# Causal softmax from one set of scores in 32-row fp32 tiles, with transposed probabilities

## The edit

S is computed once, by fp32 matmuls with 32 rows of contraction, one for each head, in four row ranges of the array, from Q and K that are turned once per batch row (no split, no stack). A fill is one or two row tiles of all four heads, one head to a ring bank; the mask and the scale are applied as the row peak is read, and the masked scores are written back in place. The exponentials are taken straight from these banks, with the peak as bias and the row sum as a second output. The probabilities are turned in 128x128 blocks, four heads to a PSUM bank, and copied by ScalarE (six blocks of a group) or VectorE (four). The inverse row sums, 16 columns, are widened by GpSimd, turned, and multiplied into the product with V. The causal selects of GpSimd and the product with ones go. The pieces of gate and up are interleaved with blocks, and one V projection more stands ahead of the first group.

The diff, cut to its core (longer runs of removed lines, which stand in the kernel above, are left out):

```diff
-        ring = [bank(f"ring{j}") for j in range(4)]
-        o_bank, sum_bank = bank("o_bank"), bank("sum_bank")
+        ring = ctx.enter_context(nc.psum_tensor("ring", [P, 4, 512], F32))
+        o_bank, pt = bank("o_bank"), bank("pt")
...
+        FILLS = ((3,), (2, 0), (1,))
+        POFF = (896, 1024, 512, 0)
+        SOFTMAX_N = NT * GH
+        BLOCKS = ((0, 3), (1, 3), (2, 3), (3, 3), (0, 2), (1, 2), (2, 2), (0, 0), (0, 1), (1, 1))
+        BY_DVE = ((2, 3), (3, 3), (1, 2), (0, 0))
+        BY_ACT = tuple(b for b in BLOCKS if b not in BY_DVE)
+        IN_EA = ((1, 3), (3, 3))
+        def fill_blocks(fill):
+            col = 0
+            for t in FILLS[fill]:
+                yield t, col, P * (t + 1)
+                col += P * (t + 1)
+        def exps_through(fill):
+            return GH * sum(len(f) for f in FILLS[:fill + 1])
...
+        def quad_released(i, *name):
+            last = {}
+            for h in sorted(range(GH), key=lambda h: released(0, *name, h)[1]):
+                s, value = released(i, *name, h)
+                last[s.name] = s, value
+            return list(last.values())
...
-                def causal(g, pair):
-                    pool.wait_ge(exp_done, START + EXPS * (2 * NG * i + 2 * g + pair + 1))
+                def widen(g):
+                    pool.wait_ge(inv_ready, START + NG * i + g + 1)
                     take_wait()
...
+                    nc.gpsimd.tensor_copy(inv_wide[:], inv[:].unsqueeze(3).to_broadcast([P, NT, GH, HD]))\
+                        .then_inc(wide_ready, 1)
...
+                def exps(g, fill, heads):
+                    for h in heads:
+                        act.wait_ge(s_read, START + len(FILLS) * GH * (NG * i + g) + GH * fill + h + 1)
+                        for t, col, width in fill_blocks(fill):
+                            nc.scalar.activation(prob[:, h, POFF[t]:POFF[t] + width], ring[:, h, col:col + width], ACT.Exp,
+                                                 scale=-1.0, bias=bias[:, t, h:h + 1],
+                                                 accum_out=total[:, t, h:h + 1]).then_inc(exp_done, 1)
+                def block_out(g, kt, qt):
+                    act.wait_ge(block_full, START + len(BLOCKS) * (NG * i + g) + BLOCKS.index((kt, qt)) + 1)
+                    nc.scalar.activation(block_of(probT, kt, qt), block_bank(kt, qt), ACT.Copy).then_inc(block_by_act, 1)
+                def rows_out(g):
+                    act.wait_ge(rows_full, START + NG * i + g + 1)
+                    nc.scalar.activation(inv_rows[:], pt[:], ACT.Copy).then_inc(rows_in, 1)
...
+                def peaks(g, fill):
+                    dve.wait_ge(*full(i, "s", g, fill, GH - 1))
+                    n = len(FILLS) * g + fill
+                    nc.vector.memset(idle[:, n:n + 1], 0.0)
                     for h in range(GH):
...
+                        for t, col, width in fill_blocks(fill):
+                            part = ring[:, h, col:col + width]
                             last = nc.vector.tensor_tensor_reduce(
-                                out=part, in0=part, in1=mask[:, S - width:S], scale=1.0, scalar=-3e38,
-                                op0=ALU.add, op1=ALU.max, accum_out=peak[:, t, 2 * pair + hh:2 * pair + hh + 1])
+                                out=part, in0=part, in1=mask[:, S - width:S], scale=-SCALE, scalar=3e38,
+                                op0=ALU.add, op1=ALU.min, accum_out=bias[:, t, h:h + 1])
                         last.then_inc(s_read, 1)
-                def heads_out(g):
-                    dve.wait_ge(sum_done, START + NG * i + g + 1)
-                    nc.vector.reciprocal(t1[:], sum_bank[:]).then_inc(o_inv, 1)
+                def block_out(g, kt, qt):
+                    dve.wait_ge(block_full, START + len(BLOCKS) * (NG * i + g) + BLOCKS.index((kt, qt)) + 1)
+                    nc.vector.tensor_copy(block_of(probT, kt, qt), block_bank(kt, qt)).then_inc(block_by_dve, 1)
+                def inverse(g):
+                    dve.wait_ge(exp_done, START + SOFTMAX_N * (NG * i + g + 1))
+                    nc.vector.reciprocal(inv[:], total[:]).then_inc(inv_ready, 1)
+                def heads_scaled(g):
+                    dve.wait_ge(rows_in, START + NG * i + g + 1)
                     dve.wait_ge(pv_done, START + NG * i + g + 1)
-                    dve.wait_ge(o_inv, START + NG * i + g + 1)
-                    nc.vector.tensor_tensor(t2[:], o_bank[:], t1[:], ALU.mult).then_inc(o_ready, 1)
+                    nc.vector.tensor_tensor(t2[:], o_bank[:], inv_rows[:], ALU.mult).then_inc(o_ready, 1)
...
+                    if g:
+                        block_out(g - 1, 0, 1)
+                        exps(g, 0, range(1))
+                        expert_turned(i, g)
+                        exps(g, 0, range(1, 2))
+                        block_out(g - 1, 1, 1)
+                        exps(g, 0, range(2, GH))
+                        rows_out(g - 1)
+                    else:
+                        exps(g, 0, range(GH))
+                        value(2)
+                    exps(g, 1, range(2))
+                    if g == 0:
+                        value(3)
+                    block_out(g, 0, 3)
+                    exps(g, 1, range(2, 3))
+                    block_out(g, 1, 3)
+                    exps(g, 1, range(3, GH))
                     if next_pair:
                         expert_rows(i, g + 1)
-                    exps(g, 0)
-                    if g < NG - 1:
-                        split(g + 1)
+                    exps(g, 2, range(GH))
+                    block_out(g, 0, 2)
                     if g:
                         heads_out(g - 1)
+                    block_out(g, 2, 2)
                     if next_pair:
                         expert_tanh(i, g + 1)
...
+                block_out(NG - 1, 0, 1)
+                if more:
+                    expert_turned(i, PAIRS)
+                block_out(NG - 1, 1, 1)
+                rows_out(NG - 1)
                 heads_out(NG - 1)
...
                 for g in range(NG):
...
+                    if g:
+                        inverse(g - 1)
+                    peaks(g, 0)
+                    if g:
                         expert_out(g)
-                    dve.wait_ge(*full(i, "shift", g))
-                    for h in (2, 3):
-                        nc.vector.tensor_copy(stacks[0][SPLIT:SHIFT, h], bank_of("shift", g)[HD * h:HD * h + 2, :])\
-                            .then_inc(shift_in[1], 1)
+                    peaks(g, 1)
+                    block_out(g, 2, 3)
+                    block_out(g, 3, 3)
+                    peaks(g, 2)
                     if g:
-                        heads_out(g - 1)
-                    if g < NG - 1:
-                        split(g + 1)
+                        heads_scaled(g - 1)
+                    block_out(g, 1, 2)
+                    if g:
+                        heads_low(g - 1)
+                    block_out(g, 0, 0)
                     if g + 1 < PAIRS or more:
                         expert_gate(i, g + 1)
-                    if g < NG - 1:
-                        stack(g + 1)
-                heads_out(NG - 1)
+                inverse(NG - 1)
+                heads_scaled(NG - 1)
+                heads_low(NG - 1)
...
+                    pe.wait_ge(qk_ready, START + 2 * NT * i + n + 1)
+                    for g in range(NG):
+                        last = nc.tensor.transpose(b[:, g * P:(g + 1) * P], qk[:, n % 2, g * P:(g + 1) * P], ident[:])
+                    last.then_inc(ring_full, 1)
+                def scores(g, fill):
+                    for s, value in quad_released(i, "s", g, fill):
+                        pe.wait_ge(s, value)
+                    banks = [bank_of("s", g, fill, h) for h in range(GH)]
+                    if g == 0 and fill == 0:
+                        pe.wait_ge(turn_ready, START + 2 * NT * (i + 1))
+                    for t, col, width in fill_blocks(fill):
+                        for h, b in enumerate(banks):
+                            d = slice(HD * h, HD * (h + 1))
+                            last = nc.tensor.matmul(b[:, col:col + width], turned[d, 0, g, t * P:(t + 1) * P],
+                                                    turned[d, 1, g, 0:width], start=True, stop=True)
+                    last.then_inc(ring_full, 1)
+                def block(g, kt, qt):
+                    n = BLOCKS.index((kt, qt))
+                    fill = [qt in f for f in FILLS].index(True)
+                    pe.wait_ge(exp_done, START + SOFTMAX_N * (NG * i + g) + exps_through(fill))
+                    if (kt, qt) not in IN_EA:
+                        before = [b for b in BLOCKS[:n] if b not in IN_EA]
+                        if before:
+                            pe.wait_ge(*copied(i, g, before[-1]))
+                        elif g:
+                            pe.wait_ge(rows_in, START + NG * i + g)
+                        else:
```

(168 more changed lines are left out.)

268 lines of the change are left out of this document (70 added, 198 removed).

## What the kernel has to compute

```python
q, k, v = (proj(Wq), proj(Wk), proj(Wv))
q = q * cos + rotate_half(q) * sin
k = k * cos + rotate_half(k) * sin
scores = jnp.einsum('bhqd,bhkd->bhqk', q, k) / math.sqrt(HD)
causal = jnp.triu(jnp.ones((S, S), bool), k=1)
scores = jnp.where(causal, -jnp.inf, scores)
attn = jax.nn.softmax(scores, axis=-1)
out = jnp.einsum('bhqk,bhkd->bhqd', attn, v)
...
x = x + attention(xn) + experts(xn)
```

## Baseline

| what | value |
| --- | --- |
| time, median of 3 runs | 1506.64 us (1503.8 to 1506.95) |
| profiled execution, its own time | 1501.36 us |
| its span | 1499.7 us |
| busy: TensorE matmul (PE), weight load (PEld) | 1415.6 us (94%), 976.9 us (65%) |
| busy: VectorE (DVE) | 1011.1 us (67%) |
| busy: ScalarE (ACT) | 488.3 us (33%) |
| busy: GpSimd (POOL) | 514.7 us (34%) |
| mean granted TensorE clock | 0.992 |

### Its profile

The page is one execution under the profiler, slowest core; times in us unless marked ns, Lnnn a source line. Parts: engine busy times, 40 slices in busy tenths (PEclk is TensorE's granted clock), DMA queues, the critical chain, the costliest instruction groups (busy, mean ns, idle before and its releaser), DMA issues.

```text
span 1499.7 us, 26201 instructions
## 1 busy us (share of the span) xinstructions
PE 1415.6 (94%) x8808; PEld 976.9 (65%) x8808; DVE 1011.1 (67%) x2722; ACT 488.3 (33%) x905; POOL 514.7 (34%) x1000
## 2 busy tenths in 40 slices
PE   6999999698999999999999999999999999999995
PEld 5878888574557655766575657565756675567553
DVE  4888887564857685668566846674768476847682
ACT  2222212013531453144314431443154315331532
POOL 0365465512521252135213421342143214321421
PEclk9999999899999999999999999999999999999998
DMA  5242431517763375337534752475247514761532
GB/s 191 85 141 98 142 125 58 193 14 229 235 213 75 120 232 195 78 132 229 182 77 144 236 171 69 144 249 165 62 145 255 168 53 158 243 176 42 183 99 35
DMA packets 140092, 219.15 MB, mean 146 GB/s; under 512 B 19152, under 2 KB 86224, under 8 KB 139936
## 3 DMA queue, kind: packets, MB, share of 16 engines
q1 hardware_dynamic: 123824, 191.75, 37.0%
q0 software_dynamic: 16144, 25.74, 9.4%
HBM read 183.77 MB, written 33.98 MB: 145 GB/s over the span
## 4 chain that ended last, share of the span: by engine, by line
PE 55%; issue 17%; DVE 3%; ACT 2%; POOL 2%; DMA 1%; DVEq 0%; POOLq 0%; ACTq 0%
PE ring L1157 8%; PE ea L1134 6%; PE ring L57 6%; PE ring L1237 6%; PE ring L1172 5%; PE eb L1134 5%; PE sum_bank L1202 5%; PE ring L1186 5%; PE o_bank L1202 5%; PE eb L1222 5%; DVE stack_q L1104 2%; DMA out_rows<-ye,now_s 1%; ACT stack_q L972 1%; PE ea L1142 1%; ACT prob L945 1%
## 5 line engine op out<-in xcount | busy, mean ns | idle before, releaser
L810 POOL TENSOR_TENSOR pool_idle<-pool_zero 128x1 f32<-128x1 f32 x296 | 68.1, 230 | 794.0 <-PE ea L1124 351.8
L1035 DVE CUSTOM_DVE_ANT_0 ring<-ring,mask 128x512 f32<-128x512 f32 (+3 forms) x512 | 234.4, 519 | 55.3 <-issue 55.3
L945 ACT ACTIVATE prob<-ring 128x512 f32<-128x512 f32 x320 | 163.4, 614 | 0.1
L57 PE MATMUL ring<-w_h,xo_h 128*128 128x512 f32 x384 | 154.8, 403 | 2.8 <-DVE xo_l L1058 1.4
L57 PE MATMUL ring<-w_h,xo_l 128*128 128x512 f32 x384 | 151.7, 395 | 0.0
L57 PE MATMUL ring<-w_l,xo_h 128*128 128x512 f32 x384 | 151.4, 394 | 0.0
L77 POOL DMA_INDIRECT slots<-entry,row_u x128 | 135.1, 1055 | 37.3 <-issue 37.3
L1042 DVE RECIPROCAL t<-sum_bank 128x512 f32<-128x512 f32 x32 | 107.4, 3358 | 59.2 <-PE sum_bank L1202 58.4
L1186 PE MATMUL ring<-stack_q,stack_k 98*128 98x512 f32 (+3 forms) x512 | 118.3, 350 | 19.6 <-ACT stack_q L972 10.1
L1157 PE MATMUL ring<-ident,parts 128*96 128x128 f32 x1024 | 123.6, 274 | 8.8 <-POOL parts L857 7.1
L1186 PEld LDWEIGHTS ring<-stack_q,stack_k 98*128 98x128 f32 x512 | 82.1, 188 | 68.9 <-issue 23.5
(11 more groups left out here) (157 smaller groups left out, 2613.3 us busy)
## 6 DMA issues: line engine op xcount, KB each, us to landing
wgu<-in_w_gate SPq DMA_DIRECT2D x64, 768.0 KB, 6.6
wgu<-in_w_up SPq DMA_DIRECT2D x64, 768.0 KB, 8.7
wdn<-in_w_down SPq DMA_DIRECT2D x64, 768.0 KB, 6.1
x_in<-in_x SPq DMA_DIRECT2D x8, 1024.0 KB, 6.0
xn_rows<-xn SPq DMA_DIRECT2D x8, 1024.0 KB, 4.5
out_rows<-y_out SPq DMA_DIRECT2D x32, 256.0 KB, 2.0
qk<-xn_rows SPq DMA_DIRECT2D x8, 1024.0 KB, 12.2
out_rows<-wo_out POOLq DMA_DIRECT2D x8, 1024.0 KB, 9.7
```

Source lines behind the costliest of these rows:

```text
L57: last = nc.tensor.matmul(out, left(a, c), right(b, c), start=(m == 0), stop=(m == len(terms) - 1))
L945: nc.scalar.activation(to, scores, ACT.Exp, scale=SCALE).then_inc(exp_done, 1)
L1035: last = nc.vector.tensor_tensor_reduce(out=part, in0=part, in1=mask[:, S - width:S], scale=1.0, scalar=-3e38, op0=ALU.add, op1=ALU.max, a ...
```

## On the chip

Run time went up by 4.1%.

The changed kernel takes 1565.67 us (median of 4 runs, 1562.09 to 1575.69) against 1506.36 us: ratio 1.0408, 95% interval 1.0358 to 1.0458, slower by 59 us. The profiled span is 1560.4 us.

A forecast was written before the change was run, and what follows sets the result against it. The prediction took the chain through the score banks, filled as one, as the bound: about 21 to 22 us per group against 24.9. Three us over 32 groups, 96 us, less some 20 given back, led to 1430 us, range 1370 to 1495.

The forecast's parts named there:

- the four score tiles run side by side: Scores of a group: four 32-row tiles priced like the row sums, as fp32 columns in quarter tiles, 2.3 us.
- The danger I named: Score tiles not side by side: some 9 us, 6.5 us more in each of 32 groups, about 1640 us; slower 0.18.
- which wait ends last: Score fills: TensorE may not refill the four ring banks before VectorE's peak reads and ScalarE's last exponential.
- the chain through a group: From the end of gate and up through inverse and three fills: about 21 to 22 us against 24.9.
- the second and the third term: Chain of a group: first fill read, 4.5 us; second fill with its copies, 7 us.
- The fourth term: Chain of a group: third fill and the interleaved gate, up and blocks, 7.5 us.
- The 0.15 us that I assumed for a row sum: Exponentials in a group's chain: 0.15 us assumed for each row sum, beside 0.61 us per 512-wide exponential.
- TensorE's own work: TensorE's work in a steady group of four heads: falls from 24.41 us busy to about 19 us.
- 3 us in each of 32 groups: Saving over all groups: three us over 32 groups, 96 us, of which some 20 are given back.
- the front changes little: Front of a batch row: changes little, since its turns of Q and K replace the first stacks.
- a granted clock of 1.00: TensorE in a steady group before the change: busy 24.41 of 24.9 us at this clock.
- the ring: Four score banks filled as one, taken to keep the group period above TensorE's work of about 19 us.

## Review

### Why the prediction was wrong

**The main cause.** I forecast 76 us less, and the kernel took 59 us more. The new softmax takes work off TensorE, but hands ScalarE and VectorE ten block copies per group, spread over it, and TensorE needs each of them before it may go on. TensorE's waits in and around the groups rose from 26.8 to 108.5 us in the whole run: 64.6 us of them are for block copies, the others for copies of V and of the turned expert output and for the gate product. In the kernel as changed two copies stand late in ScalarE's order: that of the turned expert output behind an exponential, and that of the second block of a group behind two. TensorE waited 22.3 and 21.2 us for these two alone. With the two copies moved up, and no work added or removed, the kernel took 1513.6 us instead of 1565.7; with VectorE's expert scaling also put back behind the rotary tiles it took 1490.5 us, where the kernel before takes 1504.3 us beside it. So the places of three instructions in a fixed order turned a gain of 0.8% into a loss of 4%, and make 75 of the 136 us between forecast and measurement.

**Right: the four score tiles run side by side.** I priced a group's scores at 2.3 us and feared 9 us if the 32-row tiles ran one after the other. The first fill of a group starts at 987.64 and what follows it on TensorE at 988.71, 1.07 us for four heads of 512 columns; the three fills take about 3 us. The danger I named was not the one that came.

**Wrong: which wait ends last.** I took the score banks, filled as one, for the limit: VectorE reads the peaks, ScalarE takes the exponentials, TensorE refills. In the whole run TensorE waited 0.2 us for a ring bank that an exponential had to free. What ended last was the copies out of the banks that the blocks share with the expert pair and V, and TensorE's own order behind them: the second score fill started 1.04 us after its banks were free. On the Trainium skill's page TensorEngine Tiling (Array Packing), section PSUM Bottleneck, it is said that after a speedup by tiling the copies out of PSUM may become the bottleneck and that both ScalarE and VectorE should do them. This trace agrees in part: TensorE waited 64.6 us for block copies, but both engines did share them and were busy 39% and 51% of the span, and moving two copies, without speeding any up, gave 52 us.

**Wrong: the chain through a group.** I had 2.2 us from the end of gate and up to the inverse, 4.5 us for the first fill, 7 us for the second with its copies, 7.5 us for the third with gate and up: 21 to 22 us. The trace has 2.5, 5.3, 8.3 and 8.4 us, 24.5 us in all (ends of gate and up, inverse, and starts of the next two fills at 987.13, 989.65, 994.96 and 1003.25). With the two late copies moved up the same four steps took 2.5, 4.4, 7.5 and 8.4 us, 22.9 in all. So this is the step that failed: the second and the third term let the copies run beside the exponentials, and I didn't ask what stands ahead of each copy in its engine's order; that cost 0.9 and 0.8 us a group. The fourth term is 0.9 us too small for another reason: there TensorE works without a wait. The 0.15 us that I assumed for a row sum stood in no row; its read takes 0.209 us of ScalarE, partly overlapped, and leaving all of them out gave only 13.0 us.

**Wrong: TensorE's own work.** I expected 24.4 us per group to fall to about 19; it fell to 21.3. The score fills are 0.7 us dearer than priced, the four turns of the widened inverse sums (0.58 us, from 994.38 to 994.96) stood in no term, and blocks between the pieces of gate and up make both dearer: the four matmuls behind a block take 0.80 us against 0.65 for those that follow their like, and such a block 0.59 us against the 0.48 I priced (32 turns in 3.86 us make eight blocks). The Trainium skill's page TensorEngine Tiling (Array Packing), section Key Properties, says that a change of tiling mode drains TensorE; these restarts agree with that, but no run here took it apart.

**Wrong: 3 us in each of 32 groups.** Only three of four groups took 24.8 to 25.7 us before; the fourth, without stacks for a next one, took 20.6 us, and takes 24.4 us now (from its first score fill at 1038.21 to the output projection at 1062.60). Even with my own 21.5 us per group a batch row would have won some 10 us and not 12.

**Wrong: the front changes little.** From the first turn of x to the first score fill it takes 41.1 us (921.96 to 963.10) where it took 34.2 (894.45 to 928.69). 2.8 us of the 41.1 us are the V projection that moved there and that I had counted, 1.9 us a stop with no reason in the profile. Then TensorE stands 2.7 us because VectorE has the expert scaling ahead of its rotary tiles and waits there for the output transfer of the row before. With the scaling put behind them the kernel took 1547.2 us, 18.5 us less. From its first turn of x to that of the next row this batch row took 156.7 us instead of 148.2: 6.9 us more in the front, 2.2 us more in the four groups and 0.6 us less at the end. With the V projection set aside, the front lost 4.1 us and the groups 5.0 us, where I had expected all change in the groups.

**Not in the forecast: the clock.** I took a granted clock of 1.00 for given, as in the groups before. After the change it falls in the first group of a row (0.90 over 17.1 us) and between the third and the fourth (0.94: 26.0 us against 24.5). Where useless turns filled two of the waits it rose from 0.966 to 0.980 and the kernel took 12.7 us less; where 33 us of the product with V were left out, it fell to 0.925 and the kernel took 51.5 us more. The Trainium skill's page TensorE: Matmul & The Clock Gate, section A second HAM failure mode: psum-queue depth-cycling, describes short and frequent pauses between groups of matmuls that let the clock swing between its two levels. These runs agree, with pauses of 0.7 to 2 us. But the same three pauses (0.25, 0.74 and 0.97 us) stood ahead of the expert rows at 1002.70 and at 1027.26, and only the second time did the lower level follow; what decides is not shown.

**What stays open.** With the two copies moved up and the scaling put back the kernel is still 60 us above my 1430: waits of 31.8 us for VectorE's copy of the block (3,3) ahead of the expert rows, 15.6 us for V and 14.7 us for other copies are still there. What each of them costs was not measured, nor what the dearer work of TensorE costs. Whether the ring would be the next limit once they are gone was not tried.

### What to carry to other kernels

When a change takes work off the busy engine and hands other engines more small copies, list for each copy what stands ahead of it on its engine and which bank it frees: much of the price of the change was in those positions, and moving two copies was worth 52 us here. A saving per stage has to be multiplied by the stages that really had the old time. An instruction that waits for a slow transfer must not stand ahead of the work that feeds the busy engine (18.5 us here).

### What the runs showed of the hardware

- Less work on TensorE made the kernel slower by 51.5 us, and useless work in its waits made it faster by 12.7 us; the mean granted clock went from 0.966 to 0.925 and to 0.980.
- The read of a row sum takes 209 ns of ScalarE per exponential (106.9 us in the run), and yet leaving all of them out gave only 13.0 us.
- At the start of the loop's rows TensorE stops for about 2 us in the middle of the turns of x, waiting for nothing that the profile shows (10.8 us in five places). The kernel before has no such stop, and it is also gone in the runs with the useless turns and with the product with V cut, where a wait for VectorE stands near that place instead. In each of the five rows the DMA queues that carry instructions move a packet within 0.6 us of the first turn and another 1.1 to 1.3 us behind it, and in the last row, which has no stop, they move none there; but the kernel before has such packets near that place too, and no stop. So the loading of instructions is a suspect, and the cause stays open.
